# A gated recurrent block: the gate's logit from one recurrence in one PSUM bank, both modulators from one product

**Trace summary.** The page is one execution under the profiler, slowest core; times in us unless marked ns, Lnnn a source line. Parts: engine busy times, 40 slices in busy tenths (PEclk is TensorE's granted clock), DMA queues, the critical chain, the costliest instruction groups (busy, mean ns, idle before and its releaser), DMA issues.

```text
span 715.7 us, 8102 instructions
## 1 busy us (share of the span) xinstructions
PE 667.9 (93%) x2808; PEld 490.4 (69%) x2808; DVE 550.6 (77%) x770; ACT 355.7 (50%) x725; POOL 187.5 (26%) x262
## 2 busy tenths in 40 slices
PE   3969979898899899989999999999999999999996
PEld 1534444477587668776878677867786878687884
DVE  2666787949986898698868986898689759775965
ACT  1143376833565356535653566356635653465135
POOL 5003441206245114510542054205420310021001
PEclk9989999999999999999999999999999999999998
DMA  7995899999333652465046604660566050013001
GB/s 205 310 353 199 147 247 331 337 274 273 59 50 112 101 91 35 118 111 92 12 92 140 111 8 95 139 112 5 102 118 115 12 107 1 0 29 91 0 1 59
DMA packets 51654, 85.77 MB, mean 120 GB/s; under 512 B 8464, under 2 KB 10512, under 8 KB 51614
## 3 DMA queue, kind: packets, MB, share of 16 engines
q0 software_dynamic: 16896, 33.56, 29.1%
q1 hardware_dynamic: 31230, 51.69, 20.9%
q10 hardware_dynamic: 3488, 0.01, 0.3%
HBM read 63.22 MB, written 22.04 MB: 119 GB/s over the span
## 4 chain that ended last, share of the span: by engine, by line
PE 55%; DVE 21%; ACT 9%; DMA 7%; issue 5%; POOL 2%; SPq 1%; POOLq 0%; DVEq 0%; ACTq 0%
PE bank L1095 13%; PE bank L1096 13%; PE bank L1097 13%; DMA late_y<-x_scratch 6%; PE bank L1151 3%; PE bank L1135 3%; PE bank L996 3%; DVE tr L1612 3%; DVE hb L1590 3%; PE bank L1091 2%; DMA xts<-in_xT 1%; DVE wgb L1595 1%; DVE tr L1606 1%; DVE xb L1483 1%; DVE tr L1620 1%
## 5 line engine op out<-in xcount | busy, mean ns | idle before, releaser
L1612 DVE TENSOR_TENSOR_SCAN tr<-alpha,carry,tr 128x512 f32<-128x512 f32 x48 | 58.9, 1268 | 0.0
L1606 DVE SCALAR_TENSOR_TENSOR tr<-wgb,blend_w,mod 128x512 f32<-128x512 f32 x64 | 46.0, 749 | 10.6 <-ACT mod L804 9.8
L1095 PE MATMUL bank<-th,wg_l 128*128 128x512 f32 x128 | 51.8, 405 | 0.0
L1095 PE MATMUL bank<-xh,wg_l 128*128 128x512 f32 x128 | 51.8, 404 | 0.0
L1096 PE MATMUL bank<-xl,wg_h 128*128 128x512 f32 x128 | 50.4, 394 | 0.0
L1096 PE MATMUL bank<-tl,wg_h 128*128 128x512 f32 x128 | 50.3, 393 | 0.0
L1097 PE MATMUL bank<-th,wg_h 128*128 128x512 f32 x128 | 49.8, 389 | 0.0
L1097 PE MATMUL bank<-xh,wg_h 128*128 128x512 f32 x128 | 49.8, 389 | 0.0
L819 ACT ACTIVATE carry<-tr 128x2 f32<-128x2 f32 x32 | 6.6, 205 | 79.7 <-DVE tr L1612 79.5
L611 POOL TENSOR_TENSOR rs_a<-ss_a,consts 128x1 f32<-128x1 f32 x32 | 14.3, 448 | 116.3 <-ACT hb L779 115.7
L1091 PE MATMUL bank<-xb,probT 128*128 128x512 f32 x64 | 35.7, 640 | 2.9 <-DVE xb L1483 2.9
(11 more groups left out here) (254 smaller groups left out, 1977.5 us busy)
## 6 DMA issues: line engine op xcount, KB each, us to landing
x2b<-beside_scratch POOLq DMA_DIRECT2D x12, 1024.0 KB, 9.3
xr<-rows_scratch POOLq DMA_DIRECT2D x10, 1024.0 KB, 10.6
xb<-in_x SPq DMA_DIRECT2D x8, 1024.0 KB, 14.5
result<-xr SPq DMA_DIRECT2D x7, 1024.0 KB, 4.3
x2b<-rows_scratch POOLq DMA_DIRECT2D x6, 1024.0 KB, 10.2
x_scratch<-xb SPq DMA_DIRECT2D x5, 1024.0 KB, 14.5
beside_scratch<-xts SPq DMA_DIRECT2D x5, 1024.0 KB, 14.2
late_y<-x_scratch SPq DMA_DIRECT2D x20, 256.0 KB, 2.9
```

The lines of the kernel that those rows point to most:

```text
L1095: pe.matmul(acc, wl, xh_, start=start, stop=False)
L1606: ve.scalar_tensor_tensor(t[:, d], w, blend_w[:, d, k:k + 1], mod[:, d], ALU.mult, ALU.mult).then_inc(tr_in, 1)
L1612: ve.tensor_tensor_scan(t[:, d], alpha[:, 1 + d:2 + d].broadcast_to([P, GN]), t[:, d], 0.0 if first else carry[:, k, 1 + d:2 + d], ALU.mul ...
```

**Timings so far.**

| what | us |
|---|---|
| time, median of 3 | 715.3 (713.13 to 719.34) |
| profiled execution, its own time | 717.48 |
| its span | 715.7 |
| PE (matmul) busy | 667.9 (93%) |
| PEld (weight load) busy | 490.4 (69%) |
| DVE (VectorE) busy | 550.6 (77%) |
| ACT (ScalarE) busy | 355.7 (50%) |
| POOL (GpSimd) busy | 187.5 (26%) |
| granted TensorE clock, mean | 0.983 of full |

**Task.**

```python
def causal_ema(b, tau_raw):            # h_t = alpha * h_{t-1} + b_t along time
    alpha = exp(-softplus(tau_raw)); ...
ctx = causal_ema(x, tau_ctx)
gate_in = concatenate([x, ctx], axis=-1)
wg = sigmoid(einsum('btc,ec->bte', gate_in, Wg) + bg)
gated = x * wg
h1 = gelu(einsum('btc,hc->bth', x, Wn1) + bn1)
mod = 0.5 + sigmoid(einsum('bth,dh->btd', h1, Wn2) + bn2)      # d = 0, 1
traces = vmap(causal_ema)(tau_raws, gated * mod_d)
temporal = einsum('dbtc,dc->btc', traces, softmax(blend, axis=0))
gate = sigmoid(einsum(temporal, Wtemp) + btemp)
soma = gelu(einsum(x, Wsoma) + bsoma)
out = layernorm(einsum(soma * gate, Wout)) * gamma + beta
```

**Patch.** With A the half of the gate's weights for x, C the half for the context and c the context term, the logit is L_t = A x_t + c_t, c_t = alpha c_{t-1} + C x_t. That is the same as L_t = alpha L_{t-1} + (A + C) x_t - alpha A x_{t-1}. The kernel now keeps A + C and -alpha A as weights, accumulates both products in one bank (24 matmuls, as before in two banks), and scans that bank into the gate's buffer; the add is gone. For x_{t-1} the same operand is read one element earlier: each chunk has a pad of 16 elements in front, its last one holding the last x of the group before (copied by `keep_edge` on ScalarE, or zero). The modulators' two products become one, whose partitions 0 to 63 hold one and 64 to 127 the other, spread by four half-height Tanh operations. The affine step is kept for one modulator; for the other it is folded into the multiply and into the blend. Banks are dealt in two sets, with other waits.

```diff
-        hb0 = sb("hb0", [P, GN])
+        junk_sb = sb("junk", [P, GN])
...
-            th = sb2("th", [P, KE, GN], F32R)
-            tl = sb2("tl", [P, KE, GN], F32R)
+            th_room = sb2("th", [P, KE, PAD + GN], F32R)
+            tl_room = sb2("tl", [P, KE, PAD + GN], F32R)
...
-            xh = sb2("xh", [P, KE, GN], F32R)
-            xl = sb2("xl", [P, KE, GN], F32R)
-            hb1 = sb2("hb1", [P, GN])
...
+        rooms = ((xh_room, xl_room), (th_room, tl_room))
+        pairs = tuple(tuple(t[:, :, PAD:] for t in pair) for pair in rooms)
+
+        def before_pair(g):
+            return [t[:, :, PAD - 1:PAD - 1 + GN] for t in rooms[g % 2]]
+
+        def edge(g, i):
+            return rooms[g % 2][i][:, :, PAD - 1]
+
+        def last_of(g, i):
+            return rooms[g % 2][i][:, :, PAD + GN - 1]
...
-        N1, PRE, CTX, MOD = 1, (5, 0, 2, 5), (6, 1, 3, 6), (7, 4)
-        SOMA, OUT = (2, 3, 4, 7), (3, 4, 7, 0)
-        TEMP = lambda g: (1, 2, 5, 6) if g == LAST else (3, 4, 7, 0)
-        DOWN = lambda q: 0 if q else 5
-        X2T = lambda q: (4, 7, 0, 1) if q else (5, 7, 5, 7)
-        UP = lambda q: (1, 5, 6, 2) if q else (7, 5, 7, 5)
-        X3T = lambda q: (1, 5, 6, 2) if q else (5, 7, 5, 7)
+        FIRST, SECOND = (1, 2, 5, 7), (3, 4, 0, 6)
+        X3T, OUT = FIRST, SECOND
+        N1, MOD = FIRST[0], FIRST[2]
+        CTX = (FIRST[1], FIRST[3], SECOND[0], SECOND[1])
+        SOMA = (FIRST[2], FIRST[3], SECOND[0], SECOND[1])
+        TEMP = lambda g: (FIRST[0], FIRST[1], SECOND[2], SECOND[3]) if g == LAST else SOMA
+        DOWN = lambda q: SECOND[2] if q else 5
+        X2T = lambda q: (SECOND[2], SECOND[3], FIRST[0], FIRST[1]) if q else (5, 7, 5, 7)
+        UP = lambda q: (SECOND[3], FIRST[0], FIRST[1], SECOND[2]) if q else (7, 5, 7, 5)
...
+                    def keep_edge(g):
+                        if g == 0:
+                            for j in (2, 3):
+                                beside_landed(act, 1, j)
+                        act.activation(edge(g + 1, 0), last_of(g, 0), ACT.Copy).then_inc(edge_set, 1)
+                        act.wait_ge(x3T_lo, KE * (g + 1))
+                        act.activation(edge(g + 1, 1), last_of(g, 1), ACT.Copy).then_inc(edge_set, 1)
 
                     def n1_gelu(g):
                         act.wait_ge(n1_mm, g + 1)
                         act.activation(nar[:], bank[N1][:], ACT.Gelu, bias=bias_n1[:]).then_inc(n1_act, 1)
 
-                    def mod_sigmoid(g):
+                    def mod_tanh(g):
+                        act.wait_ge(mod_mm, g + 1)
                         for d in range(2):
-                            n = 2 * g + d + 1
-                            act.wait_ge(mod_mm, n)
-                            act.activation(mod[:, d], bank[MOD[d]][:], ACT.Tanh, bias=bias_n2[:, d:d + 1], scale=0.5)\
-                               .then_inc(mod_sig, 1)
-                            act.wait_ge(mod_sig, n)
-                            act.activation(mod[:, d], mod[:, d], ACT.Identity, bias=ONE, scale=0.5)\
-                               .then_inc(mod_half, 1)
+                            own = slice(H * d, H * d + H)
+                            for to in (slice(0, H), slice(H, P)):
+                                act.activation(mod[to, d], bank[MOD][own], ACT.Tanh, bias=bias_n2[own], scale=0.5)\
+                                   .then_inc(mod_sig, 1)
+
+                    def mod_affine(g):
+                        act.wait_ge(mod_sig, 4 * (g + 1))
+                        act.activation(mod[:, 1], mod[:, 1], ACT.Identity, bias=ONE, scale=0.5).then_inc(mod_half, 1)
 
                     def keep_ctx(g, k):
                         act.wait_ge(ctx_scan, KE * g + k + 1)
-                        act.activation(carry[:, k, 0:1], hb[k % 2][:, GN - 1:GN], ACT.Copy).then_inc(ctx_kept, 1)
+                        act.activation(carry[:, k, 0:1], wgb[:, k % 2, GN - 1:GN], ACT.Copy).then_inc(ctx_kept, 1)
 
                     def sigmoid_gate(g, k):
-                        act.wait_ge(pre_add, KE * g + k + 1)
+                        act.wait_ge(ctx_kept, KE * g + k + 1)
...
+                    def wg_before_hi():
+                        act.wait_ge(w_in[0], 16)
+                        act.wait_ge(params_set, S_PARAMS)
+                        act.activation(wg_h[:, 0:KE], wg_st[:, 0:KE], ACT.Identity, scale=minus_alpha[:])\
+                           .then_inc(w_hi, 1)
+
+                    def wg_now_hi():
+                        act.wait_ge(wg_sum, 1)
+                        act.activation(wg_h[:, KE:], wg_st[:, KE:], ACT.Copy).then_inc(w_hi, 1)
...
+                        mod_tanh(g)
                         keep_ctx(g, 0)
                         sigmoid_gate(g, 0)
-                        mod_sigmoid(g)
+                        mod_affine(g)
...
                     def front(g):
-                        pe.wait_ge(x3T_hi, KE if g == 0 else KE * g + 1)
+                        pe.wait_ge(x3T_hi, KE * g + 1)
                         if g == 0:
-                            pe.wait_ge(w_lo, 3)
-                            pe.wait_ge(x1_done, NT * B)
+                            pe.wait_ge(w_lo, 1)
                         xh, xl = x3_pair(g)
                         for i in ks:
                             pe.wait_ge(x3T_lo, KE * g + i + 1)
                         last.then_inc(n1_mm, 1)
                         for k in ks:
                             if k == 0:
+                                pe.wait_ge(x3T_hi, KE * g + 2)
+                                pe.wait_ge(edge_set, 2 * (g + 1))
+                                if g == 0:
+                                    pe.wait_ge(w_lo, 3)
+                            elif k == 1:
+                                pe.wait_ge(x3T_hi, KE * g + KE)
+                            elif g > 0:
+                                pe.wait_ge(o_w, GT * (g - 1) + k - 1)
+                            elif k == 2:
+                                pe.wait_ge(x1_done, NT * B)
+                            gate_logits(g, k).then_inc(ctx_mm, 1)
+                            if k == 0:
                                 pe.wait_ge(x3T_hi, KE * g + 3)
-                            elif k == 1:
-                                pe.wait_ge(n1_act, g + 1)
-                            elif k == 2:
-                                pe.wait_ge(x3T_hi, KE * g + KE)
-                            else:
-                                pe.wait_ge(ctx_scan, KE * g + 1)
-                            by_x3(g, bank[CTX[k]][:], wg_h, wg_l, KE, chunk(k)).then_inc(ctx_mm, 1)
-                            if k == 0:
-                                pe.wait_ge(x3T_hi, KE * g + 2)
-                            elif k == 1 and g > 0:
-                                pe.wait_ge(o_done, GT * g)
-                            elif k == 3:
-                                pe.wait_ge(pre_add, KE * g + 1)
-                            by_x3(g, bank[PRE[k]][:], wg_h, wg_l, 0, chunk(k)).then_inc(pre_mm, 1)
-                            if k == 0:
                                 pe.wait_ge(n1_act, g + 1)
                                 if g == 0:
                                     pe.wait_ge(wn2_set, 2)
-                                if g > 0:
-                                    pe.wait_ge(o_done, GT * (g - 1) + 3)
-                                for d in range(2):
-                                    pe.matmul(bank[MOD[d]][:], wn2_rep[:, d], nar[:], start=True, stop=True)\
-                                      .then_inc(mod_mm, 1)
+                                pe.matmul(bank[MOD][:], wn2_half[:], nar[:], start=True, stop=True)\
+                                  .then_inc(mod_mm, 1)
+
+                    def gate_logits(g, k):
+                        acc = bank[CTX[k]][:]
+                        xh, xl = x3_pair(g)
+                        bh, bl = before_pair(g)
+                        for i in ks:
+                            split3(acc, wg_h[:, KE + i, chunk(k)], wg_l[:, KE + i, chunk(k)], xh[:, i], xl[:, i],
+                                   i == 0, False)
+                        for i in ks:
+                            last = split3(acc, wg_h[:, i, chunk(k)], wg_l[:, i, chunk(k)], bh[:, i], bl[:, i],
+                                          False, i == KE - 1)
+                        return last
 
                     def soma_in(g, k, adapted):
                         if g == 0 and k == 0:
                             pe.wait_ge(w2_lo, 1)
                         if k == 0:
-                            pe.wait_ge(pre_add, KE * g + 3)
-                        elif k == 1:
-                            pe.wait_ge(ctx_scan, KE * g + 3)
-                        elif k == 2 and adapted:
-                            pe.wait_ge(x2T_ev, KE * (g + 1) + 1)
-                        elif k == 2:
-                            pe.wait_ge(mod_sig, 2 * g + 2)
-                        elif adapted:
```

(165 more changed lines are left out.)

28 lines of the change are left out of this document (11 added, 17 removed).

**Predicted.** The prediction took TensorE to bound the groups, busy for 60 of 60 us in a middle stretch. Its sum was 715.3 - 6.9 - 7 = 701.4, say 702 us, 8 times in 10 between 694 and 712.

**Outcome.** The edit saved 1.7% of the run time.

The changed kernel takes 705.3 us (median of 4, 703.97 to 706.39); the kernel before, timed beside it, 717.3 us (median of 4). The ratio is 0.9834, with a 95% interval of 0.9803 to 0.9865: faster by 1.7%. One of the four runs of before was a slow one of 972.54 us, which the ratio leaves out but the 717.3 does not. The other three have a median of 715.3 us, and two later sets of 19 and 13 runs gave 716.3 and 716.0. So the gain is 10 to 12 us.

A forecast was written before the change was run, and what follows sets the result against it.

The forecast's parts named there:

- One modulator product less in each of eight groups, 6.9 us: TensorE's modulator products: two took 1.72 us a group, one takes half, so 0.86 us go in each of 8 groups.
- The wait ahead of soma, 7 us of 10.7: TensorE before soma_in: 7 of the 10.7 us in 5 waits for DVE's chunk 2 add counted as won.
- The other 3.7 us of the 10.7 as passed on to other waits: TensorE: the rest of the 10.7 us moves to waits for the fourth scan, split traces or late DMA.
- VectorE's trace scans start about 1.4 us later: DVE's traces: first scan needs all 24 matmuls, first Tanh follows four modulator operations; about 1.4 us, paid back by saved adds.
- The gate's logit keeps its 24 matmuls, at about 0.23 us each: Gate's logit on TensorE: matmul count stays 24, at about 0.23 us each, so no time comes off there.
- rival by which the reads one element off stream slowly: 384 matmuls reading off the aligned place: at twice 0.23 us each, 88 us added, about 790 us; given a small chance.
- The first group, which might have given another microsecond and was left out: First group, PE busy 45.6 of 50 us: may give another microsecond, not counted in the sum.

**Why the prediction was right in its total and wrong in some of its steps.**

The main cause of the gain of 10 to 12 us: in the middle six groups TensorE no longer stands still ahead of the soma product. Before, it waited there 10.7 us, in five groups, for VectorE's add on the third chunk of the gate; afterwards it is busy for 414.20 of 414.20 us. The forecast was 702 us, 13.3 less than the 715.3 of before; measured were 705.3 us, at a ratio of 0.9834 to the kernel before.

That the total came so close is in part luck. The wait that vanished was worth 3.7 us more than the 7 that were counted, and a slowing of all split matmuls, 5.7 us in the six groups, was not counted at all. Stretches below are measured from one Gelu of the hidden layer, which comes once a group, to another. A split matmul is one of the three products of high and low parts, with 512 columns; its step is the distance from its start to the next one's.

- **One modulator product less in each of eight groups, 6.9 us: right.** The two products took 1.72 us of the chain in a group, the one takes 0.86. The row in the chain of the changed kernel, in its last group:

```profile
645.32 0.86 PE bank L1228 x2
```

- **The wait ahead of soma, 7 us of 10.7: the mechanism was only half of it, and the size was too small.** The prediction gave the win to the new order of waits, with the saved adds paying for later traces. Letting the first soma chunk wait again for the third gate chunk, alone, cost 1.1 us in the six middle groups (the kernel took 708.7 us), putting the four adds a group back alone 0.1 us (708.2), and both together 9.4 us, with 8.9 us of waits; that kernel took 720.2 us, no better than before. So in these groups the shorter VectorE chain and the new order of waits each do nearly the whole job.

- **The other 3.7 us of the 10.7 as passed on to other waits: wrong in the six groups.** None was passed on there. (In the first group TensorE did come to wait for the fourth scan; see below.) The step behind it, that VectorE's trace scans start about 1.4 us later, did not come true either. From the Gelu to the first trace scan the fourth group took 383.20 - 371.79 = 11.4 us before and 375.41 - 365.11 = 10.3 after. The estimate added the four half-height Tanh operations to the chain in full. But ScalarE does them while it would have waited for the gate's scan and add, and VectorE finds the modulators ready, where from 200 us on it used to wait 8.6 us in all for them. Here are the rows of VectorE in that group, before and after:

```profile
381.27 0.75 DVE L1606 SCALAR_TENSOR_TENSOR tr<-wgb,blend_w,mod 128x512 f32<-128x512 f32 x1 [0.71 <-ACT mod L804]
382.53 0.75 DVE L1606 SCALAR_TENSOR_TENSOR tr<-wgb,blend_w,mod 128x512 f32<-128x512 f32 x1 [0.51 <-ACT mod L804]
383.20 2.45 DVE L1612 TENSOR_TENSOR_SCAN tr<-alpha,carry,tr 128x512 f32<-128x512 f32 x2
```

```profile
373.41 0.69 DVE L1651 SCALAR_TENSOR_TENSOR wgb<-wgb,soma 128x512 f32<-128x512 f32 x1 [1.04 <-ACT wgb L839]
374.13 0.69 DVE L1655 SCALAR_TENSOR_TENSOR tr<-mod,wgb 128x512 f32<-128x512 f32 x1
374.74 0.74 DVE L1658 SCALAR_TENSOR_TENSOR tr<-wgb,blend_w,mod 128x512 f32<-128x512 f32 x1
375.41 2.45 DVE L1664 TENSOR_TENSOR_SCAN tr<-alpha,carry,tr 128x512 f32<-128x512 f32 x2
```

- **"The gate's logit keeps its 24 matmuls, at about 0.23 us each": this is the step that failed.** The count is right, but 0.23 us, and with it the tacit assumption that the step stays what it was, was too coarse for a kernel with 252 such matmuls a group. The mean step rose from 0.2281 to 0.2317 us, in every stage of a group, and took back 0.9 us a group. The pads of 16 elements ahead of each operand chunk do it: without them, and with aligned reads, the step was 0.2282 and the kernel took 699.8 us; with the pads and the same aligned reads it was 0.2317 and 706.2 us. The prediction had a rival by which the reads one element off stream slowly. Matmuls did slow, but those reads are not the cause: aligning them with the pads kept changed neither the step nor the span.

- **The first group, which might have given another microsecond and was left out: 0.8 us came of it.** From its Gelu to the next it took 78.7 us in place of 79.5, but it began 1.1 us later. Its waits moved rather than vanished: 4.5 us in three places before, one of 6.1 us after, since the new banks make the fourth soma chunk wait for the fourth scan. A lower clock came with this wait: TensorE stood still from 180.6 to 186.6 us, and from 184.8 us on the granted clock was at 0.50, the lower of its two levels, for 6.8 us. Ten steps of the soma product from 187.23 us on took 4.27 us, where ten at 0.2317 us make 2.32: some 2 us lost, by this estimate. The row of that stretch is shown below (length; PE, PEld, DVE, ACT, POOL; clock; DMA share; GB/s). In the kernel before, the granted clock of this group was 1.00.

```profile
184.80:191.60 6.80, 4.96 (x12) 3.90 (x13) 6.39 (x9) 3.96 (x8) 0.00 (x0) 0.50 0.00 1
```

The sum of the six middle groups then reads: waits -10.7, six products -5.2, pads +5.7 (measured without them), together -10.2 of the measured -12.7. Another 1.6 us is the clock. In the third group of the kernel before, TensorE waited ahead of soma for 2.7 us, until 321.8 us, and 0.8 us later its granted clock was at 0.50 for 3.4 us; its eight steps there make 1.8 us at 0.2281 each:

```profile
322.60:326.00 3.40, 3.40 (x10) 2.62 (x9) 3.37 (x5) 2.73 (x5) 0.06 (x1) 0.50 0.77 142
```

The kernel before with its tiles moved by 32 bytes has such a stretch too, 1.4 us behind a wait of 2.4 us. None of the five kernels in which these waits are gone, or come to 0.4 us in all, shows one in the six groups, and the one with both parts put back, whose waits are as long as 2.4 us, shows none either. So the lower clock seems to belong to the cost of the old waits in some executions, which was not tried by itself. About 1 us stays unexplained.

What it is about the pads that slows the matmuls was not tried: it may be the longer rows, or the places of the operand tiles relative to each other and to the weights, which the pads shift too. A common shift of all these tiles is not the cause: 32 bytes in the kernel before left its step at 0.2281 us.

The Trainium skill, "TensorE: Matmul & The Clock Gate", section "Wait — 56ns, not 53.3ns?", puts back-to-back matmuls of 512 columns at 215.7 ns on a warm clock. The traces differ: here they step at 228 to 232 ns, each with a weight load of its own, and the step depends on the layout of the operands.

**What to carry to other kernels.**

When a waiting engine is relieved both by a shorter chain and by a later need, test the two alone and together: here each was nearly enough in the middle groups (0.1 and 1.1 us lost alone, 9.4 together), and the parts do not add up. On a saturated TensorE, a change of layout that touches no instruction count still has to be priced, by the distance from start to start before and after; 4 ns on each matmul cost this kernel 1% here (706.2 us with the pads, 699.8 without). And ahead of adding an operation's time to a chain, look whether its engine was idle at that place. A stand-still can cost more than its length: look at the granted clock right behind it.

**What the runs showed of the hardware.**

- A pad of 16 elements in each 512-element chunk of the split operands raised the mean step of 512-column matmuls from 0.2281 to 0.2317 us. It did so in stages that read nothing one element off, and also where the padded tiles are loaded as weights: the output product went from 0.2269 to 0.2317 us. Without the pads the mean was 0.2282.
- Reading the moving operand one 4-byte element off its aligned place was free, with the pads in place: the six groups took 414.2 us either way.
- Right behind stand-stills of TensorE of 2.4, 2.7 and 6.1 us the granted clock was at its lower level for 3.4, 3.4 and 6.8 us (the last beginning inside the stand-still). Waits of 2.9 and 2.1 us in the kernel before had no such stretch behind them.
- In the first group of the changed kernel, two trace scans of VectorE, 2.33 us for a pair elsewhere, take 6.64 us while GpSimd splits a weight. The rows of DVE and POOL:

```profile
178.23 6.64 DVE L1664 TENSOR_TENSOR_SCAN tr<-alpha,tr 128x512 f32<-128x512 f32 x2
```

```profile
178.15 4.53 POOL L613 TENSOR_TENSOR wt_l<-wt_l_f,wt_h 128x2048 fp32r<-128x2048 f32 x1 [0.52 <-ACT wt_h L898]
```

The 4.3 us lost are about the length of the POOL operation, and TensorE's one long wait hangs on the scan behind this pair. The Trainium skill, "SBUF — State Buffer", section "Terms", describes a port pair shared by VectorE and GpSimd as an exclusive lock, held for a whole instruction, on which the loser blocks fully. This pair of rows agrees with it: the GpSimd operation started 0.08 us earlier, and the scans took longer by 4.3 us.
